# Cross-attention and expert layer on one core: a batch's softmax reciprocals reach the heads' rows by DMA instead of by matmul

## The chip, the cores and the metric

The kernel runs on one core of a Trainium2 chip. The metric is the device time of one execution, in microseconds (us).

## The reference

The reference is one transformer layer. It normalises `x` (4 batches of 256 latents, width 128), attends with 16 heads of 64 to a context (4 batches of 512 rows), adds the result to `x`, and then adds a mixture of 8 expert networks, of which each token takes two. What matters here is the end of the attention:

```
attn = jnp.clip(attn, -11.0, 11.0)
attn = jax.nn.softmax(attn, axis=-1)
out = jnp.einsum('bhns,bhsd->bhnd', attn, v)
out = out.transpose(0, 2, 1, 3).reshape(b, n, INNER)
return out @ Wo + bo
```

The kernel divides late. It computes the unnormalised product of exponentials and values ("PV") per head, and for each head and query the sum of the exponentials. The division is a product with the reciprocal of that sum, which is one number for each head and query, while PV has 64 rows for each head. So the 16 rows of reciprocals of a batch have to be repeated over 64 rows each.

## The kernel before

The attention is cut into 16 units, four for each batch; unit n = 4b + s holds four heads (two pairs) of batch b. Each engine has its program written out by hand in one order, with semaphores between the engines, and all go through slots n = 0 to 15. In slot n, TensorE computes the first half of the scores of unit n, the PV product of unit n-1 (`weigh`, L467), the second half of the scores (L448), the values, queries and keys of the next units (L390 to L392), and what there is of the work per batch. ScalarE takes the exponentials (L747) and copies PV out of PSUM into `o_sb` (`take`, L761). VectorE turns the keys (`rotate_sin` L945, `rotate_cos` L950, `rotate_sum` L958 and L959) and clips the exponentials (L964). GpSimd adds the exponentials over the keys (L1236 into `half_sum`, L1244 into `key_sum`).

The end of batch b-1 is spread over the slots of batch b:

- s = 0: TensorE finishes the sums (`sums`, L481) in PSUM bank 5. VectorE takes the reciprocal in place (L969), splits it in two parts (L971, L972) and writes `recip_parts`.
- s = 1: `spread`, two matmuls of the selector `sel_head` with `recip_parts` (L495), puts the reciprocals of four heads on their 128 x 512 rows in bank 5. VectorE multiplies them with `o_sb` into `o_scaled` (`scale`, L980), and bank 5 is free for the next two matmuls. `spread` 0 stands between PV and the second half of the scores, `spread` 1 behind the scores.
- s = 2: `spread` 2 behind the scores, `spread` 3 at the end of the slot, `scale` 2 and 3.
- s = 3: `project` (L502) multiplies `o_scaled` with the output weights, and `residual` (L988) adds the result to `x`.

`o_sb` has four places, one for each unit of a batch. `take` of unit n therefore waits until `scale` has read the unit four earlier. Batch 3 has no slots behind it: its reciprocals are spread among the first matmuls of the expert part, from n = 4 on. In slots 13 and 14 the first half of the tokens is routed too: TensorE transposes the normalised rows (L396) into bank 4, which is PV's bank, so these transposes wait for `take` of unit 12.

SyncE issues the DMAs, in order, each behind its own waits: the second weights of the experts (L372) wait for a VectorE step of slot 7, and a table (L376) for the split of the last context.

Of the kernel before, what the change touches and what calls it, by code (L numbers as in the profile page):

```python
# [7 lines left out]
F32 = mybir.dt.float32  # L8
# [123 lines left out]
SPLIT_UNIT = (2, 5, 8)  # L132
CLEAR_UNIT = 12
SEL_UNIT = 15
BIAS_UNIT = 3


def build(nc, x, ctx_in, cos_t, sin_t, vecs, wk, wq, wv, wo, bo, router_t, w1_t, b1_t, w2_t, b2, consts, out):
    stack = ExitStack()
    with stack:  # L140
        def sb(name, shape, dt=F32):
            return stack.enter_context(nc.sbuf_tensor(name, shape, dt))

        def sem(name):
            return stack.enter_context(nc.semaphore(name))
# [15 lines left out]
        x_parts = sb("x_parts", [P, 2, 2, NQ], F32R)  # L161
        o_sb = sb("o_sb", [P, PAIRS, NQ])
        o_scaled = sb("o_scaled", [P, PAIRS, NQ])
# [86 lines left out]
        TURN_B = (4, 5, 5, 4, 4)  # L250
        SPREAD_B, SPREAD_LAST_B = (5, 5, 5, 5), (5, 2, 3, 5)
        COMB_B, UP_B, RESULT_B, TURNED_B = (1, 4), (6, 7), (0, 5), (2, 2, 3)
# [132 lines left out]
        def _(pe):  # L385
# [98 lines left out]

            def spread(b, k, banks=SPREAD_B):

                if k == 0:
                    pe.wait_ge(sel_done, 1)
                    pe.wait_ge(recip_done, b + 1)
                again = [j for j in range(k) if banks[j] == banks[k]]  # L490
                if again:
                    pe.wait_ge(scaled_done, b * 4 + again[-1] + 1)
                for pair in (2 * k, 2 * k + 1):
                    dst = bank(banks[k])[:, (pair % 2) * NQ:(pair % 2) * NQ + NQ]
                    ins = mm(dst, sel_head[:, pair, :], recip_parts[:], start=True, stop=True)  # L495
                ins.then_inc(spread_done, 1)
# [43 lines left out]
            def slot(n):  # L540
# [9 lines left out]
                if n:  # L550
                    weigh(n - 1)
                if s == 1 and b:
                    spread(b - 1, 0)
                if s == 3 and b:
# [9 lines left out]
                if n == UNITS - 1:  # L564
                    pe.wait_ge(pv_taken, n)
                    route(0, 2)
                if s in (1, 2) and b:
                    spread(b - 1, s)
                if n + 1 < UNITS:
# [5 lines left out]
                if n + 2 < UNITS:  # L575
# [8 lines left out]
                    keys(n + 2)  # L584
                if s == 2 and b:
                    spread(b - 1, 3)
                if s == 3:
# [88 lines left out]
            for n in range(2, CHUNKS * FT + LAG):  # L676
                if n < CHUNKS * FT:
                    up(n)
                if n == PROJECT_AT + 1:
                    project(B - 1)  # L680
                if n == ROUTE_AT[2]:
                    route(1, 2)
                if n >= LAG:
                    down(n - LAG)
                if n == 2:
                    sums(UNITS - 2)
                    sums(UNITS - 1)
                if n == FT + 1:
                    spread_weights(E)
                if n in SPREAD_AT:  # L690
                    for k in (0, 1, 2) if n == SPREAD_AT[0] else (3,):
                        spread(B - 1, k, SPREAD_LAST_B)
# [8 lines left out]
        def _(act):  # L701
# [53 lines left out]
            def take(n):  # L755
                b, g = divmod(n, G)
                act.wait_ge(pv_done, 2 * n + 2)
                after(act, scaled_done, (b - 1) * 4 + g + 1)
                if n == 0:
                    act.wait_ge(sel_done, 1)  # L760
                copy(flat(o_sb[:, 2 * g:2 * g + 2, :]), bank(PV_B)).then_inc(pv_taken, 1)  # L761

# [137 lines left out]
        def _(dve):  # L900
# [65 lines left out]
            def reciprocals(b):  # L966
                dve.wait_ge(sums_done, b * G + G)
                sums_in = bank(SUM_B)[:, 0:NQ]
                chain.link(v.reciprocal(sums_in, sums_in))  # L969
                after(dve, spread_done, b * 4)  # L970
# [4 lines left out]
            def scale(b, k, banks=SPREAD_B):  # L975
                dve.wait_ge(spread_done, b * 4 + k + 1)
                dve.wait_ge(pv_taken, b * G + k + 1)
                if k == 0:
                    after(dve, y_done, b)
                v.tensor_tensor(flat(o_scaled[:, 2 * k:2 * k + 2, :]), bank(banks[k]),  # L980
                                flat(o_sb[:, 2 * k:2 * k + 2, :]), ALU.mult).then_inc(scaled_done, 1)

# [97 lines left out]
            def slot(n):  # L1080
# [4 lines left out]
                if more:  # L1085
                    rotate_sin(n + 1)
                    rotate_cos(n + 1)
                if s == 1 and b:
                    scale(b - 1, 0)
                if more:  # L1090
                    rotate_sum(n + 1)
# [6 lines left out]
                if n == ROUTE_UNIT[3]:  # L1098
                    route(0, "split")
                if s in (1, 2) and b:  # L1100
                    scale(b - 1, s)
                if n == SEL_UNIT:
# [83 lines left out]
            for n in range(CHUNKS * FT):  # L1186
                if n == SPREAD_AT[0]:
                    scale(B - 1, 0, SPREAD_LAST_B)
                if n == ROUTE_AT[0]:
# [4 lines left out]
                if n == SPREAD_AT[0]:  # L1194
                    for k in (1, 2, 3):
                        scale(B - 1, k, SPREAD_LAST_B)
                if n == PROJECT_AT:
# [148 lines left out]
```

## Time and profile before

| | |
|---|---|
| time, median of 3 runs | 297.32 us (297.16 to 297.39) |
| time of the profiled execution | 296.8 us |
| its span, first to last instruction | 295.0 us |
| TensorE busy | 277.4 us (94%) |
| VectorE busy | 206.6 us (70%) |
| GpSimd busy | 193.4 us (66%) |
| ScalarE busy | 163.8 us (56%) |
| mean granted TensorE clock | 0.986 of full speed |

The span is what the trace covers; the time has 1.8 us more around it. Slots 5 to 14 of the attention lie between 83.8 us and 214.1 us of the span. A share of busy time is a mean over the whole span; what bounds a slot is read from the slot.

### The profile page before, as it was taken

What the parts mean: (1) busy time and instruction counts of PE and PEld (TensorE: products, weight loads), DVE (VectorE), ACT (ScalarE), POOL (GpSimd) and SP (SyncE); (2) the same over time, 40 slices, a digit from 0 to 9 for tenths busy, and PEclk for the clock granted to TensorE, in tenths of its full rate; (3) what the DMA queues carried; (4) which work ended last, traced back from release to release, by engine and by line L of the source; (5) the groups of instructions that cost most, each with busy time, mean ns of one, the idle gap of its engine ahead of it and who ended that gap; (6) DMA issues with size and microseconds to landing.
All of it is one profiled execution on the core that took longest, in us unless ns stands there. A gap on an engine that the chain in (4) does not pass through costs nothing.

```text
span 295.0 us, 6320 instructions
## 1 busy us (share of the span) xinstructions
PE 277.4 (94%) x2522; PEld 213.3 (72%) x2522; DVE 206.6 (70%) x357; ACT 163.8 (56%) x243; POOL 193.4 (66%) x149
## 2 busy tenths in 40 slices
PE   7698999949999999999999999999899999979995
PEld 7586777737777788777768777777677688758883
DVE  5899774495377968468796946699769395874543
ACT  2647976354755453455654344546534663658872
POOL 2325969938576849499395949528683865769882
PEclk9999999968999999999999999999999999999999
DMA  6980000000000000032000000000000000000101
GB/s 215 350 255 0 2 2 1 2 0 2 0 2 1 2 2 0 12 134 72 3 0 2 2 0 2 2 0 2 0 3 0 2 1 2 1 0 0 39 0 36
DMA packets 7613, 8.52 MB, mean 29 GB/s; under 512 B 912, under 2 KB 6432, under 8 KB 7328
## 3 DMA queue, kind: packets, MB, share of 16 engines
q1 hardware_dynamic: 7584, 8.12, 8.8%
q8 instruction: 20, 0.33, 0.5%
q14 instruction: 9, 0.07, 0.1%
HBM read 7.59 MB, written 0.52 MB: 28 GB/s over the span
## 4 chain that ended last, share of the span: by engine, by line
PE 64%; DVE 13%; POOL 12%; issue 6%; ACT 3%; DMA 1%; POOLq 1%; DVEq 0%; ACTq 0%
PE ps L448 17%; PE ps L467 17%; POOL w_split L1304 10%; PE ps L390 7%; PE ps L392 6%; PE ps L391 6%; PE ps L502 4%; PE ps L481 2%; PE ps L396 2%; DVE cT_all L918 2%; POOL rstd L1226 1%; PE ps L495 1%; DVE rope_s L945 1%; DVE ps L969 1%; DVE ps L950 1%
## 5 line engine op out<-in xcount | busy, mean ns | idle before, releaser
L1236 POOL TENSOR_TENSOR half_sum<-e_buf 128x512 f32<-128x512 f32 x64 | 88.0, 1396 | 64.9 <-DVE e_buf L964 64.9
L747 ACT ACTIVATE e_buf<-ps 128x1024 f32<-128x1024 f32 x64 | 64.0, 1027 | 67.3 <-PE ps L448 67.3
L964 DVE TENSOR_SCALAR e_buf<-e_buf 128x1024 f32<-128x1024 f32 x64 | 59.3, 951 | 33.5 <-ACT e_buf L747 33.5
L448 PE MATMUL ps<-q_sb,k_rot 32*128 32x256 f32 x1024 | 64.3, 387 | 3.0 <-DVE k_rot L1159 1.5
L448 PEld LDWEIGHTS ps<-q_sb,k_rot 32*128 32x128 f32 x1024 | 49.4, 184 | 14.5 <-issue 9.6
L467 PE MATMUL ps<-e_buf,v_sb 128*64 128x256 f32 x512 | 58.8, 382 | 0.0
L467 PEld LDWEIGHTS ps<-e_buf,v_sb 128*64 128x64 f32 x512 | 35.3, 137 | 21.5 <-issue 5.3
L1304 POOL TENSOR_TENSOR w_split<-e_buf,w_split 128x512 fp32r<-128x512 f32 x31 | 40.0, 1303 | 11.7 <-ACT w_split L869 8.4
L1244 POOL TENSOR_TENSOR key_sum<-half_sum 128x512 f32<-128x512 f32 x32 | 44.0, 1395 | 1.3
L1173 DVE TENSOR_TENSOR e_buf<-e_buf,ps 128x512 f32<-128x512 f32 x32 | 21.4, 685 | 18.5 <-ACT e_buf L863 12.4
L863 ACT ACTIVATE e_buf<-ps,b_sb 128x512 f32<-128x512 f32 x32 | 21.9, 688 | 7.7 <-PE ps L392 7.6
L869 ACT CAST w_split<-e_buf 128x512 fp32r<-128x512 f32 x32 | 19.7, 614 | 10.8 <-DVE e_buf L1173 10.8
L737 ACT COPY v_sb<-ps 128x512 f32<-128x512 f32 x32 | 18.6, 588 | 7.1 <-PE ps L392 5.2
L390 PE MATMUL ps<-w_split,c_parts 128*128 128x256 f32 x64 | 19.6, 306 | 1.7 <-DVE k_rot L959 1.7
L761 ACT COPY o_sb<-ps 128x512 f32<-128x512 f32 x16 | 9.3, 584 | 18.4 <-PE ps L467 10.7
L980 DVE TENSOR_TENSOR o_scaled<-ps,o_sb 128x512 f32<-128x512 f32 x16 | 10.8, 686 | 11.6 <-PE ps L495 11.6
L391 PE MATMUL ps<-w_split,c_parts 128*128 128x256 f32 x64 | 18.6, 291 | 0.0
L392 PE MATMUL ps<-w_split,c_parts 128*128 128x256 f32 x64 | 18.6, 290 | 0.0
L945 DVE TENSOR_TENSOR rope_s<-ps,sin_sb 128x1024 f32<-128x1024 f32 x15 | 18.2, 1217 | 0.4 <-PE ps L392 0.3
L950 DVE TENSOR_TENSOR ps<-ps,cos_sb 128x1024 f32<-128x1024 f32 x15 | 18.3, 1219 | 0.0
L1226 POOL TENSOR_TENSOR rstd<-var_eps,minus_half 128x4 f32<-128x4 f32 (+3 forms) x6 | 7.8, 1303 | 12.6 <-DVE var_eps L915 12.6
L390 PEld LDWEIGHTS ps<-w_split,c_parts 128*128 128x128 f32 x64 | 12.7, 198 | 4.1 <-DVE k_rot L959 2.5
(128 smaller groups left out, 482.6 us busy)
## 6 DMA issues: line engine op xcount, KB each, us to landing
w_ffn_raw<-w_t SPq DMA_DIRECT2D x2, 1024.0 KB, 5.8
cT_all<-ctx_in SPq DMA_DIRECT2D x1, 768.0 KB, 8.1
e_buf<-wk SPq DMA_DIRECT2D x1, 512.0 KB, 3.9
e_buf<-wq SPq DMA_DIRECT2D x1, 512.0 KB, 4.6
e_buf<-wv SPq DMA_DIRECT2D x1, 512.0 KB, 5.9
o_sb<-consts SPq DMA_DIRECT2D x1, 512.0 KB
wo_sb<-wo SPq DMA_DIRECT2D x1, 512.0 KB
cT_all<-consts SPq DMA_DIRECT2D x1, 512.0 KB, 3.5
```

The source lines that it names most:

```text
L390: mm(dst, w, m, start=start, stop=False)
L391: mm(dst, w_lo, m, start=False, stop=False)
L392: return mm(dst, w, m_lo, start=False, stop=stop)
L448: ins = mm(bank(h)[:, (kt % 2) * NQ:(kt % 2 + 1) * NQ], k_rot[rows, n % 2, half, kt * P:(kt + 1) * P], q_sb[rows, n % 2, half, :], start=( ...
L467: ins = mm(bank(PV_B)[DH * odd:DH * odd + DH, pair * NQ:(pair + 1) * NQ], v_sb[:, n % 2, kt, h * DH:(h + 1) * DH], e_at(n, kt // 2)[:, h, ...
L747: nc.scalar.activation(e_at(n, r)[:, 2 * i:2 * i + 2, :, :].rearrange("p h k q -> p (h k q)"), flat(ps[i][:, :, :]), ACT.Exp, scale=SCALE) ...
L863: nc.scalar.activation(act_out[:, n % BUF, :], bank(UP_B[n % 2]), ACT.Gelu, bias=b1_sb[:, f:f + 1]).then_inc(gelu_done, 1)
L964: v.tensor_scalar(e, e, E_MIN, E_MAX, ALU.max, ALU.min).then_inc(clip_done, 1)
L1173: v.tensor_tensor(mid[:, n % BUF, :], act_out[:, n % BUF, :], bank(COMB_B[n // 2 % 2]), ALU.mult).then_inc(mid_done, 1)
L1236: ins = nc.gpsimd.tensor_tensor(half_sum[:, r, heads, :], e[:, heads, 0, :], e[:, heads, 1, :], ALU.add)
L1244: ins = nc.gpsimd.tensor_tensor(flat(key_sum[:, n % 3, heads, :]), flat(half_sum[:, 0, heads, :]), flat(half_sum[:, 1, heads, :]), ALU.add)
L1304: nc.gpsimd.tensor_tensor(mid_lo[:, n % BUF, :], mid[:, n % BUF, :], mid_hi[:, n % BUF, :].bitcast(F32), ALU.subtract).then_inc(mid_lo_don ...
```

## The change

The matmuls that spread the reciprocals of batches 0, 1 and 2 are gone (24 of L495), and so are the two instructions that split these reciprocals (L971, L972). VectorE now writes the reciprocal into `recip` in SBUF. SyncE stores its 16 rows in a tensor in device memory, `recips`, with four DMAs of four rows of 1 KB, waits for them, and then loads them back with two DMAs, one for the even and one for the odd heads, each of which writes the reciprocals of 8 heads on 64 partitions of `o_scaled` (512 KB each). `scale` multiplies `o_scaled` in place with `o_sb`. All four `scale` of a batch now stand in slot s = 2, two of them between `rotate_cos` and `rotate_sum`. `o_sb` has five places instead of four. Batch 3 is spread by matmuls as before.

```diff
+O_GROUPS = 5
-        o_sb = sb("o_sb", [P, PAIRS, NQ])
+        o_sb = sb("o_sb", [P, 2 * O_GROUPS, NQ])
+        recips = nc.dram_tensor("recips", [B - 1, HEADS, NQ], F32, kind="Internal").ap()
...
+            def spread_reciprocals(b):
+
+                heads = recips[b].rearrange("(g j) q -> j g q", j=GH)
+                sp.wait_ge(recip_done, b + 1)
+                for j in range(GH):
+                    sp.dma_start(heads[j], recip[32 * j:32 * j + G, :]).then_inc(recip_stored, 16)
+                sp.wait_ge(recip_stored, (b + 1) * GH * 16)
+                after(sp, y_done, b)
+                pairs = recips[b].rearrange("(p o) q -> o p q", o=2)
+                for odd in range(2):
+                    sp.dma_start(o_scaled[DH * odd:DH * odd + DH, :, :],
+                                 pairs[odd].partition_broadcast(DH)).then_inc(recip_spread, 16)
...
             sp.dma_start(w_ffn_raw[:], w1_t).then_inc(in_up, 16)
+            spread_reciprocals(0)
             sp.wait_ge(w12_lo_done, 2)
             sp.dma_start(w_ffn_raw[:], w2_t).then_inc(in_down, 16)
+            spread_reciprocals(1)
...
             sp.dma_start(exp_raw, consts[:, C_EXP:C_EXP + E * P]).then_inc(in_exp, 16)
+            spread_reciprocals(2)
...
             def take(n):
-                b, g = divmod(n, G)
                 act.wait_ge(pv_done, 2 * n + 2)
-                after(act, scaled_done, (b - 1) * 4 + g + 1)
+                after(act, scaled_done, n - O_GROUPS + 1)
...
             def reciprocals(b):
                 dve.wait_ge(sums_done, b * G + G)
                 sums_in = bank(SUM_B)[:, 0:NQ]
+                if b < B - 1:
+                    after(dve, recip_stored, b * GH * 16)
+                    v.reciprocal(recip[:], sums_in).then_inc(recip_done, 1)
+                    return
...
+            def scale(b, k):
+
+                at = flat(o_scaled[:, 2 * k:2 * k + 2, :])
+                if k == 0:
+                    dve.wait_ge(recip_spread, (b + 1) * 32)
                 dve.wait_ge(pv_taken, b * G + k + 1)
+                v.tensor_tensor(at, at, o_rows(b * G + k), ALU.mult).then_inc(scaled_done, 1)
...
-                if s == 1 and b:
+                if s == 2 and b:
                     scale(b - 1, 0)
+                    scale(b - 1, 1)
                 if more:
                     rotate_sum(n + 1)
...
-                if s in (1, 2) and b:
-                    scale(b - 1, s)
+                if s == 2 and b:
+                    scale(b - 1, 2)
```

On TensorE, in slot 5 of the program before, the two pairs of L495 stand between PV (L467) and the scores (L448), and between the scores and the values (L390):

```order
L467 MATMUL ps<-e_buf,v_sb 64x256 x7
L495 MATMUL ps<-recip_parts,sel_head 128x256 [waits recip_done,sel_done]
L495 MATMUL ps<-recip_parts,sel_head 128x256
L448 MATMUL ps<-q_sb,k_rot 128x256 [waits exp_done]
L448 MATMUL ps<-q_sb,k_rot 128x256 x15
L495 MATMUL ps<-recip_parts,sel_head 128x256 [waits scaled_done]
L495 MATMUL ps<-recip_parts,sel_head 128x256
L390 MATMUL ps<-w_split,c_parts 128x256 [waits rope_done]
```

In the changed program the four rows of L495 are gone and nothing else in this stretch is moved. On VectorE, from the reciprocal at the end of slot 4 to the turned keys of slot 6, the program before reads:

```order
L969 RECIPROCAL ps<-ps 128x256 [waits sums_done]
L971 CAST recip_hi<-ps 128x256 [waits dve_chain]
L972 SCALAR_TENSOR_TENSOR recip_parts<-recip_hi,sel_sum_minus,ps 128x256 [waits dve_chain]
L945 TENSOR_TENSOR rope_s<-ps,sin_sb 128x1024 [waits rope_done,k_filled]
L950 TENSOR_TENSOR ps<-ps,cos_sb 128x1024
L980 TENSOR_TENSOR o_scaled<-ps,o_sb 128x512 [waits pv_taken,spread_done]
L958 TENSOR_TENSOR k_rot<-ps,rope_s 128x512 [waits k_cos,k_sin,scores_done]
L959 TENSOR_TENSOR k_rot<-ps,rope_s 128x512
L964 TENSOR_SCALAR e_buf<-e_buf 128x1024 [waits exp_done] x2
L980 TENSOR_TENSOR o_scaled<-ps,o_sb 128x512 [waits pv_taken,spread_done]
```

The changed program has, from slot 6's `rotate_sin` (L963 there) to its last clip (L982 there):

```order
L963 TENSOR_TENSOR rope_s<-ps,sin_sb 128x1024 [waits rope_done,k_filled]
L968 TENSOR_TENSOR ps<-ps,cos_sb 128x1024
L1002 TENSOR_TENSOR o_scaled<-o_scaled,o_sb 128x512 [waits pv_taken,recip_spread]
L1002 TENSOR_TENSOR o_scaled<-o_scaled,o_sb 128x512 [waits pv_taken]
L976 TENSOR_TENSOR k_rot<-ps,rope_s 128x512 [waits k_cos,k_sin,scores_done]
L977 TENSOR_TENSOR k_rot<-ps,rope_s 128x512
L982 TENSOR_SCALAR e_buf<-e_buf 128x1024 [waits exp_done] x2
L1002 TENSOR_TENSOR o_scaled<-o_scaled,o_sb 128x512 [waits pv_taken]
L982 TENSOR_SCALAR e_buf<-e_buf 128x1024 [waits exp_done]
L1002 TENSOR_TENSOR o_scaled<-o_scaled,o_sb 128x512 [waits pv_taken]
L982 TENSOR_SCALAR e_buf<-e_buf 128x1024 [waits exp_done]
```

The `scale` that stood in slot 5 now stand in slot 6, and both operands of each lie in SBUF; the first of them waits for the two broadcast DMAs. On SyncE's queue six DMAs of batch 1 now stand between the second expert weights and the table:

```order
L395 DMA w_ffn_raw<-w_t 128x2048 [waits w12_lo_done]
L360 DMA recips<-recip 4x256 [waits recip_done]
L360 DMA recips<-recip 4x256 x3
L365 DMA o_scaled<-recips 64x8x256 [waits y_done,recip_stored]
L365 DMA o_scaled<-recips 64x8x256
L400 DMA cT_all<-consts 128x1024 [waits c_hi_done,split_done]
```

Before, the weights and the table followed each other directly.

## Rows read from the trace of the kernel before

**Rows 1.** The page's first part: busy time, share of the span, instructions.
```profile
PE 277.4 (94%) x2522; PEld 213.3 (72%) x2522; DVE 206.6 (70%) x357; ACT 163.8 (56%) x243; POOL 193.4 (66%) x149
```

**Rows 2.** Windows of slots 6 and 13: length, then busy time per engine, clock, DMA.
```profile
95.96:107.88 11.92, 11.91 (x125) 9.15 (x125) 8.71 (x9) 7.07 (x9) 8.12 (x7) 1.00 0.01 1
189.17:202.06 12.89, 12.62 (x130) 9.49 (x129) 12.49 (x18) 6.04 (x8) 7.13 (x6) 1.00 0.01 1
```

**Rows 3.** Timeline, slots 12 to 15: [idle before it <- what ended the idle time].
```profile
188.13 1.76 DVE L969 RECIPROCAL ps<-ps 128x256 f32<-128x256 f32 x1
190.78 3.06 DVE L918 TENSOR_SCALAR cT_all<-x_all,mv,rstd 128x128 f32<-128x128 f32 x4
196.03 0.67 DVE L980 TENSOR_TENSOR o_scaled<-ps,o_sb 128x512 f32<-128x512 f32 x1
196.79 0.59 ACT L761 COPY o_sb<-ps 128x512 f32<-128x512 f32 x1 [3.60 <-DVE o_scaled L980]
197.43 0.66 PE L396 MATMUL ps<-ident,cT_all 128*128 128x128 f32 x4 [0.27 <-ACT o_sb L761]
...
214.06 2.01 PE L448 MATMUL ps<-q_sb,k_rot 32*128 32x256 f32 x32 [1.46 <-ACT e_buf L747]
```

**Rows 4.** Timeline, TensorE, slots 8 and 9: start, length, engine, line, operation.
```profile
131.58 0.38 PE L390 MATMUL ps<-w_split,c_parts 128*128 128x256 f32 x1
131.81 0.28 PE L391 MATMUL ps<-w_split,c_parts 128*128 128x256 f32 x1
...
142.04 0.50 PE L495 MATMUL ps<-recip_parts,sel_head 128*128 128x256 f32 x2
142.47 2.01 PE L448 MATMUL ps<-q_sb,k_rot 32*128 32x256 f32 x32
144.41 0.50 PE L495 MATMUL ps<-recip_parts,sel_head 128*128 128x256 f32 x2
144.75 0.28 PE L390 MATMUL ps<-w_split,c_parts 128*128 128x256 f32 x1
144.88 0.28 PE L391 MATMUL ps<-w_split,c_parts 128*128 128x256 f32 x1
```

**Rows 5.** Timeline, VectorE and TensorE, slots 4 to 10.
```profile
82.87 1.76 DVE L969 RECIPROCAL ps<-ps 128x256 f32<-128x256 f32 x1
97.68 1.22 DVE L950 TENSOR_TENSOR ps<-ps,cos_sb 128x1024 f32<-128x1024 f32 x1
99.64 0.68 DVE L959 TENSOR_TENSOR k_rot<-ps,rope_s 128x512 f32<-128x512 f32 x1
103.44 0.50 PE L495 MATMUL ps<-recip_parts,sel_head 128*128 128x256 f32 x2
...
135.47 1.75 DVE L969 RECIPROCAL ps<-ps 128x256 f32<-128x256 f32 x1
151.48 1.22 DVE L950 TENSOR_TENSOR ps<-ps,cos_sb 128x1024 f32<-128x1024 f32 x1
153.44 0.68 DVE L959 TENSOR_TENSOR k_rot<-ps,rope_s 128x512 f32<-128x512 f32 x1
156.11 0.50 PE L495 MATMUL ps<-recip_parts,sel_head 128*128 128x256 f32 x2
```

**Rows 6.** By line: issue of a small broadcast; landings of 1 MB loads, then output stores.
```profile
L368 SPq DMA_DIRECT2D bo_sb<-bo x1: 1240/1240/1240, 11.8 to 11.8; - x1
...
DMA to landing us min/median/max: 4.9/5.8/6.7
...
DMA to landing us min/median/max: 1.9/1.9/2.3
```

**Rows 7.** By line, durations ns min/median/max; and GpSimd's timeline beside L1053 of VectorE.
```profile
L980 DVE TENSOR_TENSOR o_scaled<-ps,o_sb x16: 671/688/693, 89.9 to 241.0; 128x512 f32<-128x512 f32 x16
...
L1014 DVE TENSOR_TENSOR w_split<-xT_all,w_split x2: 677/986/1294, 208.8 to 258.2; 128x512 fp32r<-128x512 f32 x2
...
109.36 3.44 POOL L1236 TENSOR_TENSOR half_sum<-e_buf 128x512 f32<-128x512 f32 x2 [3.94 <-DVE e_buf L964]
```

More of the change, by code:

```diff
@@ L203, in build, with o_rows @@
         x_rows = xT_all[:].rearrange("p a (t d) -> p (a t) d", d=D)
+        def o_rows(n):
+            at = 2 * (n % O_GROUPS)
+            return flat(o_sb[:, at:at + 2, :])
         def e_at(n, r):
@@ L250, in build @@
         TURN_B = (4, 5, 5, 4, 4)
-        SPREAD_B, SPREAD_LAST_B = (5, 5, 5, 5), (5, 2, 3, 5)
+        SPREAD_LAST_B = (5, 2, 3, 5)
         COMB_B, UP_B, RESULT_B, TURNED_B = (1, 4), (6, 7), (0, 5), (2, 2, 3)
@@ L306, in build @@
         scaled_done = sem("scaled_done")
+        recip_stored = sem("recip_stored")
+        recip_spread = sem("recip_spread")
         y_done = sem("y_done")
@@ L483, in sums, with spread @@
                 ins.then_inc(sums_done, 1)
-            def spread(b, k, banks=SPREAD_B):
+            def spread(k):
                 if k == 0:
                     pe.wait_ge(sel_done, 1)
-                    pe.wait_ge(recip_done, b + 1)
-                again = [j for j in range(k) if banks[j] == banks[k]]
+                    pe.wait_ge(recip_done, B)
+                again = [j for j in range(k) if SPREAD_LAST_B[j] == SPREAD_LAST_B[k]]
                 if again:
-                    pe.wait_ge(scaled_done, b * 4 + again[-1] + 1)
+                    pe.wait_ge(scaled_done, (B - 1) * 4 + again[-1] + 1)
                 for pair in (2 * k, 2 * k + 1):
-                    dst = bank(banks[k])[:, (pair % 2) * NQ:(pair % 2) * NQ + NQ]
+                    dst = bank(SPREAD_LAST_B[k])[:, (pair % 2) * NQ:(pair % 2) * NQ + NQ]
                     ins = mm(dst, sel_head[:, pair, :], recip_parts[:], start=True, stop=True)
@@ L551, in slot @@
                     weigh(n - 1)
-                if s == 1 and b:
-                    spread(b - 1, 0)
                 if s == 3 and b:
@@ L566, in slot @@
                     route(0, 2)
-                if s in (1, 2) and b:
-                    spread(b - 1, s)
                 if n + 1 < UNITS:
@@ L584, in slot @@
                     keys(n + 2)
-                if s == 2 and b:
-                    spread(b - 1, 3)
                 if s == 3:
@@ L691, in _ @@
                     for k in (0, 1, 2) if n == SPREAD_AT[0] else (3,):
-                        spread(B - 1, k, SPREAD_LAST_B)
+                        spread(k)
                 if n in ROUTE_AT[:2]:
@@ L755, in take @@
             def take(n):
-                b, g = divmod(n, G)
                 act.wait_ge(pv_done, 2 * n + 2)
-                after(act, scaled_done, (b - 1) * 4 + g + 1)
+                after(act, scaled_done, n - O_GROUPS + 1)
                 if n == 0:
                     act.wait_ge(sel_done, 1)
-                copy(flat(o_sb[:, 2 * g:2 * g + 2, :]), bank(PV_B)).then_inc(pv_taken, 1)
+                copy(o_rows(n), bank(PV_B)).then_inc(pv_taken, 1)
             def route(r, part):
@@ L973, in reciprocals, with scale_last @@
                                        ALU.add).then_inc(recip_done, 1)
-            def scale(b, k, banks=SPREAD_B):
-                dve.wait_ge(spread_done, b * 4 + k + 1)
+            def scale(b, k):
+                at = flat(o_scaled[:, 2 * k:2 * k + 2, :])
+                if k == 0:
+                    dve.wait_ge(recip_spread, (b + 1) * 32)
                 dve.wait_ge(pv_taken, b * G + k + 1)
+                v.tensor_tensor(at, at, o_rows(b * G + k), ALU.mult).then_inc(scaled_done, 1)
+            def scale_last(k):
+                dve.wait_ge(spread_done, k + 1)
+                dve.wait_ge(pv_taken, (B - 1) * G + k + 1)
                 if k == 0:
-                    after(dve, y_done, b)
-                v.tensor_tensor(flat(o_scaled[:, 2 * k:2 * k + 2, :]), bank(banks[k]),
-                                flat(o_sb[:, 2 * k:2 * k + 2, :]), ALU.mult).then_inc(scaled_done, 1)
+                    dve.wait_ge(y_done, B - 1)
+                v.tensor_tensor(flat(o_scaled[:, 2 * k:2 * k + 2, :]), bank(SPREAD_LAST_B[k]),
+                                o_rows((B - 1) * G + k), ALU.mult).then_inc(scaled_done, 1)
             def residual(b):
@@ L1087, in slot @@
                     rotate_cos(n + 1)
-                if s == 1 and b:
+                if s == 2 and b:
                     scale(b - 1, 0)
+                    scale(b - 1, 1)
                 if more:
@@ L1099, in slot @@
                     route(0, "split")
-                if s in (1, 2) and b:
-                    scale(b - 1, s)
+                if s == 2 and b:
+                    scale(b - 1, 2)
                 if n == SEL_UNIT:
@@ L1187, in _ @@
                 if n == SPREAD_AT[0]:
-                    scale(B - 1, 0, SPREAD_LAST_B)
+                    scale_last(0)
                 if n == ROUTE_AT[0]:
@@ L1195, in _ @@
                     for k in (1, 2, 3):
-                        scale(B - 1, k, SPREAD_LAST_B)
+                        scale_last(k)
                 if n == PROJECT_AT:
```

1 line of the change is left out of this document (removed).

## The prediction, made before the run

> **What bounds the kernel now.** I read the shares first: TensorE is busy for 277.4 us of 295.0, every other engine for 70% or less [rows 1]. That is a mean, so I cut the attention at the starts of its slots, where the change lies. In slot 6 TensorE is busy for 11.91 us of 11.92 at the full clock, and VectorE, ScalarE and GpSimd have 3 to 5 us to spare [rows 2]. There the order of the matmuls is the time, and what is taken out of that order shortens the kernel unless something else comes in late. Slot 13 is different: it lasts 12.89 us and VectorE is busy for 12.49 of them [rows 2]. The timeline shows the reader a chain there: VectorE's reciprocal and its two followers, four normalisations, the turning of keys, `scale` at 196.03, for which ScalarE has waited 3.60 us, ScalarE's copy at 196.79, and only then TensorE's transposes at 197.43 [rows 3].
>
> **What is removed on TensorE.** The ends of matmuls in a trace overlap the next ones, so I go by starts. The first pair of spreads starts at 142.04 and the scores behind it at 142.47: 0.43 us. The second pair takes 144.41 to 144.75, which is 0.34, but the matmul behind it is then followed after 0.13 us, where without a spread (slot 8) the first one behind the scores takes 0.23 (131.58 to 131.81) [rows 4]. So taking it away gives 0.34 - 0.10 = 0.24 us. I count the pairs of the slot s = 2 the same, since one stands behind the scores too and the other again at a change between the two kinds of matmul. A batch gives 0.43 + 3 x 0.24 = 1.15 us, batches 0 and 1 together 2.30 us.
>
> For batch 2 the pairs fall in slots 13 and 14. In slot 13, 0.43 + 0.24 go. The copy of PV no longer waits for `scale`, as the fifth buffer lets it run once unit 8 is scaled, so the wait of 0.27 us before the transposes goes as well [rows 3]. VectorE's part is shorter by the two splitting instructions (from the end of the reciprocal, 188.13 + 1.76 = 189.89, to 190.78: 0.89 us) and by two `scale` (1.3 us), so it follows TensorE and doesn't hold it up again: all told 0.9 to 1.1 us, I take 1.0. In slot 14 the first pair stands ahead of the values, whose copies ScalarE makes before the exponentials for which TensorE waits 1.46 us at 214.06 [rows 3]; it gives its 0.24. The last pair runs inside that wait and gives nothing. Batch 2: 1.2 us. Sum: 2.30 + 1.2 = 3.5 us.
>
> **What is added: the way through memory.** It starts at the end of the reciprocal and must end when `scale` 0 comes up behind `rotate_cos`. For batch 0 that is from 82.87 + 1.76 = 84.63 to 97.68 + 1.22 = 98.90, less the 0.67 us by which slot 5 gets shorter: 13.6 us. For batch 1, from 135.47 + 1.75 = 137.22 to 151.48 + 1.22 = 152.70 less 0.67: 14.8 us [rows 5]. Batch 2 I take to be like these. In that time SyncE issues four stores, waits for the last, and issues two loads. No row has such a load. Low bound: a store lands in 1.9 us and 1 MB in 4.9 [rows 6]; with six issues at no time beside it this is 6.8 us. High bound: all six issues at 1.24 us, as the one small broadcast of before, 2.3 us for the store, and each half as slow as the slowest whole megabyte, one behind the other, 6.7 us twice [rows 6]: 7.4 + 2.3 + 13.4 = 23.1 us. I take 11 us: the halves together are one megabyte, so 5.8 us, the store 2.3, and issues of under 0.5 us each. That is hidden, with some 2.6 us to spare. The second expert weights go out at the end of slot 7 and land 6.7 us later at most [rows 6], a slot ahead of batch 1's stores; the table is now queued behind batch 1's loads but isn't used before slot 12. Neither costs anything. If the landing came after 13.6 us, VectorE would stand ahead of `rotate_sum`, the turned keys would be late, and then TensorE's values.
>
> The Trainium skill (DMA: Bandwidth & Descriptors, on the anatomy of one DMA) says that each DMA carries some 2 us that don't depend on its size, mostly the confirmation of the write, heaviest for device memory. An estimate by it is 2 us for the stores, 2 us and 2.4 us for the megabyte, 6.4 us before issues; the output stores' 1.9 us agree.
>
> **What is moved on VectorE.** Twelve multiplications go from PSUM and SBUF to SBUF alone. Before they took 671 to 693 ns. The nearest row for two SBUF operands is L1014, which took 677 ns once and 1294 ns the other time, when GpSimd was at work [rows 7]. So each costs between 0 and 0.61 us more, and GpSimd gets slower in turn: its pair of additions took 3.44 us beside such an instruction [rows 7]. Two of them now stand ahead of the turned keys. Slot 6: the keys are ready at 99.64 + 0.68 = 100.32 before; now 0.67 earlier and 1.3 to 2.5 later, 100.9 to 102.2; TensorE's values need them at 103.44 - 0.67 = 102.8, which still holds. Slot 10: 154.12 becomes 154.7 to 156.0, needed at 156.11 - 0.67 = 155.4 [rows 5]: a new wait of 0 to 0.6 us, of which I take 0.2. In slot 14 the transposed tokens' matmuls stand ahead of the values too and give more room. VectorE's total in the slots s = 2 stays under the slot: 8.71 in slot 6 [rows 2], 1.4 for two more `scale`, up to 1.2 if both are stretched, makes 11.3 of 11.5 us. The two later `scale` used to wait for matmuls and no longer do, which gives some of it back.
>
> The Trainium skill (SBUF — State Buffer, on who interferes with whom) speaks against this move: VectorE with two SBUF inputs contends with a GpSimd instruction that reads SBUF, with one input it doesn't. By it all twelve could be stretched, as by the row's 1294 ns. The sum by the short row would be 3.5 us, by the long one 2.9.
>
> **Sum.** 3.5 - 0.2 = 3.3 us. Behind slot 14 the work is the same and is only moved to the left. The span goes from 295.0 to 291.7 and the profiled execution from 296.8 to 293.5; the median of the runs shown is 0.52 above it, so 297.32 - 3.3 = 294.0 us.
>
> **The rivals.**
> - *The loads land late, and the kernel gets slower* (12%). The place is VectorE's `scale` 0 in slots 6, 10 and 14. Both halves read the same 16 KB again and again and write only 64 partitions, which no row of before shows at any rate. With landing after D us, TensorE waits for D - 13.6 - 1.8 in slot 6 and D - 14.8 - 0.7 in slot 10 (the room behind each: 102.8 - 100.9 and 155.4 - 154.7); slot 14 I count like slot 6, though the router's matmuls give it more room. At D = 16.6 the three are 3.5 us and cancel the gain; beyond that each microsecond costs three. At 18.4 us (six issues at 0.45, a store of 2.3, 6.7 us twice) they sum to 3.0 + 2.9 + 3.0 = 8.9 us, and the time is 297.3 - 3.5 + 8.9 = 302.7 us. Against it: the megabyte of before at 4.9 to 6.7 us.
> - *VectorE and GpSimd hold each other up* (15%). All of the twelve stretched, the clips behind them late, the whole 0.6 us in slot 10 and as much in slots 6 and 14 and in the PV product behind each: 1 to 2.4 us of the gain go, 294.8 to 296.4 us. For it: 11.3 of 11.5 us above.
> - *The removed matmuls lay in shade* (5%), and the time stays within 0.6 us of 297.3. Against it: TensorE without a gap in slot 6.
> - *The forecast* (68%): a gain of 2.5 to 4.3 us, 293.0 to 294.8.
>
> **How the numbers follow.** 0.2% of the time is 0.6 us, about what a measurement can tell from no change. Faster: 68 + 15 = 83%. Same: 5%. Slower: 12%. The range reaches from the forecast's low end over the second rival, 293.0 to 296.7 us; that leaves out the slower case and most of the unchanged one. The forecast's own range is 293.0 to 294.8.
>
> **What would show it.** Right: slot 6 at 11.4 to 11.5 us instead of 11.9; no wait of TensorE for the turned keys above 0.6 us; the transposes of slot 13 without a wait; the loads landing within 11 us or so of the reciprocal; `scale` at 0.7 to 1.3 us. Wrong: VectorE idle before `scale` 0 of a batch with a DMA as what ends it, or TensorE waiting for L976 or L977's keys in slots 6, 10 and 14. The prediction fails mainly by the broadcast's rate, which I had to infer.

## The result, and the profile after

The changed kernel takes 294.15 us (median of 4 runs, 294.10 to 294.35) where the kernel before took 297.36: a ratio of 0.988, with a 95% interval of 0.984 to 0.992. A second comparison (`after_again` below) gave 294.62 against 297.23, ratio 0.991 (0.988 to 0.994). 294.0 us were predicted. The span fell from 295.0 to 292.3 us.

The page of the changed kernel, its line of busy times, its clock, and what moved by DMA (the numbers of the fourth line are bytes moved in 40 equal slices):

```profile
PE 273.8 (94%) x2498; PEld 209.8 (72%) x2498; DVE 208.2 (71%) x351; ACT 163.4 (56%) x243; POOL 195.9 (67%) x149
...
PEclk9999999998999999999999999999999999999999
DMA  6980000000006000030900000060000000000101
GB/s 204 346 276 0 2 2 1 2 0 2 0 4 145 2 2 0 10 138 2 220 0 2 0 2 2 2 146 2 0 2 0 3 1 0 3 0 0 36 3 36
...
o_scaled<-recips SPq DMA_DIRECT2D x6, 512.0 KB, 6.0
```

Against [rows 1], TensorE has 24 matmuls and 3.6 us of busy time less; VectorE is busy for 1.6 us more, although it lost six instructions. Three new blocks of DMA stand in the slices around 90, 140 and 190 us.

The windows of slots 6, 13 and 14 (length, then busy time of TensorE, its weight loads, VectorE, ScalarE, GpSimd, then clock and DMA):

```profile
95.22:106.69 11.47, 11.46 (x122) 8.56 (x121) 10.53 (x13) 6.95 (x9) 9.18 (x6) 1.00 0.01 1
186.81:199.22 12.41, 12.12 (x125) 8.96 (x125) 12.07 (x14) 6.14 (x8) 7.01 (x6) 1.00 0.41 87
199.22:210.99 11.77, 10.08 (x118) 7.71 (x117) 11.77 (x13) 6.16 (x8) 9.23 (x7) 1.00 0.01 1
```

Slot 6 is 0.45 us shorter than in [rows 2] and still full on TensorE. Slot 13 is only 0.48 shorter, and VectorE is still busy for nearly all of it. In slot 14 VectorE now has no idle time at all.

All slots of TensorE, from the starts of their first scores in the timelines, with the part from the last PV product to the end. Slots with equal work agree between executions to 0.02 us (slot 3, which isn't in the table, excepted), which makes them a finer measure than the times of whole runs:

| kernel | 5 | 6 | 9 | 10 | 13 | 14 | 15 | rest |
|---|---|---|---|---|---|---|---|---|
| before | 12.13 | 11.92 | 12.12 | 11.93 | 12.89 | 12.00 | 14.37 | 66.57 |
| changed | 11.45 | 11.47 | 11.45 | 11.47 | 12.41 | 11.77 | 14.46 | 66.85 |
| after_again | 11.45 | 11.47 | 11.45 | 11.47 | 12.40 | 11.77 | 14.48 | 66.92 |
| matmuls_back | 12.12 | 11.94 | 12.13 | 11.94 | 12.50 | 12.00 | 14.38 | 68.06* |
| five_buffers | 12.12 | 11.94 | 12.12 | 11.92 | 12.89 | 12.00 | 14.37 | 67.94* |
| first_pair_back | 11.88 | 11.46 | 11.88 | 11.45 | 12.41 | 11.77 | 14.46 | 66.87 |
| norm_early | 11.45 | 11.47 | 11.45 | 11.46 | 11.83 | 11.77 | 14.37 | 67.93* |
| norm_early_again | 11.47 | 11.44 | 11.46 | 11.45 | 11.85 | 11.76 | 14.38 | 67.92* |
| both_moves | 11.45 | 11.47 | 11.45 | 11.46 | 11.83 | 11.76 | 14.68 | 66.58 |
| norm_early_behind | 11.45 | 11.47 | 11.45 | 11.46 | 11.83 | 11.76 | 14.37 | 66.64 |
| loads_twice | 11.45 | 12.47 | 11.46 | 12.94 | 12.40 | 11.76 | 15.96 | 66.89 |

A star marks executions in which TensorE's granted clock fell in the middle of the expert part (0.79 on average over 8 us); more of this at the end.

So the gain up to slot 15 is 0.68 + 0.45 + 0.67 + 0.46 + 0.48 + 0.23 = 2.97 us, and with a net 0.1 us from the slots that aren't in the table, and 0.09 lost in slot 15, the last PV product starts 2.98 us earlier (228.43 and 225.45). Of this 0.28 is lost in the rest, 66.57 against 66.85.

The way through memory for batch 0, on SyncE's queue, and the DMA's rate in slices of 0.3 us of the stretch 84 to 96:

```profile
84.59 1.27 SPq L360 DMA_DIRECT2D recips<-recip  x4
86.85 1.32 SPq L365 DMA_DIRECT2D o_scaled<-recips  x2
...
GB/s 0 0 0 0 14 14 10 10 7 0 0 0 0 0 123 280 362 253 201 229 219 208 215 239 236 225 215 212 164 120 24 0 0 0 0 0 0 0 0 0
```

The reciprocal ends at 82.81 + 1.75 = 84.56. The stores are issued in 1.27 us and confirmed at 86.85; the loads end in slice 31, at 93.3. That is 8.8 us. VectorE's timeline shows when they are wanted:

```profile
82.81 1.75 DVE L989 RECIPROCAL recip<-ps 128x256 f32<-128x256 f32 x1
...
96.47 1.22 DVE L968 TENSOR_TENSOR ps<-ps,cos_sb 128x1024 f32<-128x1024 f32 x1
97.60 2.45 DVE L1002 TENSOR_TENSOR o_scaled<-o_scaled,o_sb 128x512 f32<-128x512 f32 x2
...
100.58 0.68 DVE L977 TENSOR_TENSOR k_rot<-ps,rope_s 128x512 f32<-128x512 f32 x1
...
104.68 1.78 DVE L1002 TENSOR_TENSOR o_scaled<-o_scaled,o_sb 128x512 f32<-128x512 f32 x1
```

The first multiplication comes at 97.60, 13.0 us after the reciprocal, with no wait in front of it. The pair takes 2.45 us instead of 1.3. The keys are ready at 101.26, and TensorE's values start at 102.71 without a wait.

### The profile page after: what moved, and what is told of

It reads as the page before. It is cut to its first block, busy times and chain, and to the rows that moved or that the text cites. A ratio compares the mean times of both kernels' runs of the same rounds, so it can differ in the third digit from the quotient of the medians.

```text
span 292.3 us, 6272 instructions
## 1 busy us (share of the span) xinstructions
PE 273.8 (94%) x2498; PEld 209.8 (72%) x2498; DVE 208.2 (71%) x351; ACT 163.4 (56%) x243; POOL 195.9 (67%) x149
## 4 chain that ended last, share of the span: by engine, by line
PE 47%; POOL 25%; issue 13%; DVE 10%; ACT 2%; DMA 1%; POOLq 1%; DVEq 0%; ACTq 0%
PE ps L473 13%; PE ps L492 12%; POOL w_split L1334 10%; POOL half_sum L1266 9%; PE ps L415 6%; POOL key_sum L1274 5%; PE ps L417 5%; PE ps L416 5%; PE ps L527 3%; PE ps L506 2%; POOL rstd L1256 1%; PE ps L421 1%; DMA cT_all<-ctx_in 1%; DVE stats L925 1%; DVE rope_s L963 1%
## 5 line engine op out<-in xcount | busy, mean ns | idle before, releaser
L982 DVE TENSOR_SCALAR e_buf<-e_buf 128x1024 f32<-128x1024 f32 x64 | 56.4, 906 | 40.3 <-ACT e_buf L766 40.3
L1274 POOL TENSOR_TENSOR key_sum<-half_sum 128x512 f32<-128x512 f32 x32 | 44.9, 1423 | 1.3
L415 PE MATMUL ps<-w_split,c_parts 128*128 128x256 f32 x64 | 20.2, 316 | 2.3 <-DVE k_rot L977 2.3
L416 PE MATMUL ps<-w_split,c_parts 128*128 128x256 f32 x64 | 18.6, 290 | 0.0
L417 PE MATMUL ps<-w_split,c_parts 128*128 128x256 f32 x64 | 18.6, 290 | 0.0
L963 DVE TENSOR_TENSOR rope_s<-ps,sin_sb 128x1024 f32<-128x1024 f32 x15 | 18.1, 1209 | 0.3
L527 PEld LDWEIGHTS ps<-wo_sb,o_scaled 128*128 128x128 f32 x128 | 14.7, 192 | 1.2 <-issue 1.2
```

Source lines behind the costliest of these rows:

```text
L415: mm(dst, w, m, start=start, stop=False)
L416: mm(dst, w_lo, m, start=False, stop=False)
L417: return mm(dst, w, m_lo, start=False, stop=stop)
L527: ins = mm(bank(SUM_B)[:, t * D:(t + 1) * D], o_scaled[:, pair, t * P:(t + 1) * P], wo_sb[:, pair, :], start=(pair == 0), stop=(pair == PA ...
L982: v.tensor_scalar(e, e, E_MIN, E_MAX, ALU.max, ALU.min).then_inc(clip_done, 1)
L1274: ins = nc.gpsimd.tensor_tensor(flat(key_sum[:, n % 3, heads, :]), flat(half_sum[:, 0, heads, :]), flat(half_sum[:, 1, heads, :]), ALU.add)
```

## The experiments

**The changed kernel again.**

> The changed kernel, timed once more in five rounds beside the kernel before, for a narrower interval. All theories: 294.1 to 294.3 us, 3.1 to 3.2 us under the kernel before.

Measured: 294.62 us (294.05 to 295.18), against 297.23. Its slots are those of the first trace to 0.02 us (table). The difference of the medians, 2.6 us, is less than expected. The profiled executions of the two traces of the changed kernel differ by 1.1 us (spans of 292.3 and 293.4), and 1.07 of it lies in slot 3 (19.10 and 20.17 us), where TensorE's clock falls; the last section shows it.

**The matmuls put back, read by nobody.**

```diff
+            def idle_spread(b, k):
+                if k == 0:
+                    pe.wait_ge(recip_done, b + 1)
+                for pair in (2 * k, 2 * k + 1):
+                    mm(bank(SUM_B)[:, (pair % 2) * NQ:(pair % 2) * NQ + NQ], sel_head[:, pair, :], recip_hi[:],
+                       start=True, stop=True)
...
+                if s == 1 and b:
+                    idle_spread(b - 1, 0)
...
+                if s in (1, 2) and b:
+                    idle_spread(b - 1, s)
...
+                if s == 2 and b:
+                    idle_spread(b - 1, 3)
```

> The changed kernel with the 24 matmuls put back at their old places; they multiply the selector with an array of zeros into bank 5, and nobody reads them. Theory A (the gain is the time in which TensorE issued these matmuls): slots 5, 6, 9 and 10 get back their old length, 2.3 us, and slots 13 and 14, where VectorE now ends last, 0.3 to 0.9 us: 296.7 to 297.4 us. Theory B (the gain came from ScalarE's copy and VectorE no longer waiting for the spread): at most 1 us comes back, 294.2 to 295.2 us.

Measured: 297.14 us, ratio to the kernel before 1.000 (0.997 to 1.003). Theory B is out as the main cause. The windows of slots 5 and 6:

```profile
84.87:96.99 12.12, 12.12 (x125) 9.10 (x125) 7.93 (x9) 6.94 (x10) 9.63 (x8) 1.00 0.39 89
96.99:108.93 11.94, 11.93 (x125) 9.17 (x124) 11.01 (x14) 7.07 (x9) 9.19 (x7) 1.00 0.01 1
```

With the DMAs and the moved multiplications in place, the matmuls alone bring back the old lengths. They cost 2.29 us in slots 5, 6, 9 and 10, 0.10 in slot 13 and 0.23 in slot 14, 2.62 of the 2.97 us gained up to slot 15. The other 0.39 us, slot 13 at 12.50 instead of 12.89, don't come back: what was left out of VectorE's chain there (the two splitting instructions and a `scale`) accounts for them by the timelines, though no run tests it alone. They are too small to see in the median of whole runs.

**The fifth buffer alone, in the kernel before.**

```diff
-        o_sb = sb("o_sb", [P, PAIRS, NQ])
+        o_sb = sb("o_sb", [P, 2 * 5, NQ])
...
-                after(act, scaled_done, (b - 1) * 4 + g + 1)
+                after(act, scaled_done, n - 5 + 1)
```

> The kernel before with the fifth place in o_sb alone: matmuls, splits and scales as before. Theory A (the buffer only frees the transposes of slot 13): slot 13 gets from 12.89 to between 12.5 and 12.9 us, since VectorE's chain still sets the keys there; all other slots keep their length to 0.02 us; 296.9 to 297.3 us. Theory B (the buffer, not the matmuls, made the gain): slots 5 and 6 fall below 12.13 and 11.92 us, and the time below 296 us.

Measured: 297.50 us against 296.99, ratio 0.999 (0.996 to 1.003); slot 13 at 12.89, as before. ScalarE's copy is early now, and the slot doesn't care:

```profile
195.96 0.59 ACT L760 COPY o_sb<-ps 128x512 f32<-128x512 f32 x1 [1.64 <-PE ps L467]
198.36 0.67 DVE L958 TENSOR_TENSOR k_rot<-ps,rope_s 128x512 f32<-128x512 f32 x1
198.22 0.66 PE L396 MATMUL ps<-ident,cT_all 128*128 128x128 f32 x4
```

The transposes start 7.92 us into the slot instead of 8.26. But the keys of the next unit end at 199.03, and the values start at 199.08, 8.78 us into the slot. The wait of 0.27 us in [rows 3] was not the last one of the slot.

**Only the first pair put back.** The edit is the first of the three calls of `idle_spread` above.

> The changed kernel with only the first pair of each batch put back (6 matmuls between PV and the scores, of zeros, read by nobody). Theory A (the first pair costs 0.43 us, each later pair 0.24): slots 5 and 9 get from 11.45 to 11.88 us, slot 6 and 10 stay at 11.47; together with slot 13 about 1 us, 295.1 to 295.4 us. Rival (all four pairs cost the same): slots 5 and 9 at 11.74.

Measured: 295.41 us (294.80 to 296.06), ratio 0.993 (0.991 to 0.996).

```profile
83.54:95.42 11.88, 11.88 (x123) 8.84 (x122) 7.91 (x9) 6.83 (x10) 9.61 (x8) 1.00 0.40 92
187.49:199.90 12.41, 12.31 (x127) 9.25 (x127) 12.05 (x14) 6.14 (x8) 7.01 (x6) 1.00 0.37 87
```

Slot 5 is longer by exactly 0.43 us. Slot 13 isn't longer at all: its TensorE is busier by 0.19 us and idle by as much less, so the matmuls are hidden there behind VectorE. The expectation had counted some 0.15 us for slot 13.

**The normalisations moved out of slot 13's chain.**

```diff
                 clip(n, 0, 1)
+                if n == ROUTE_UNIT[1]:
+                    route(0, "norm")
...
-                if n == ROUTE_UNIT[1]:
-                    route(0, "norm")
```

> The changed kernel, with VectorE's four normalisations of slot 12 moved from behind the reciprocal to a gap of 3.3 us ahead of the slot's last two clips. Theory C (slot 13 kept half of its gain back because VectorE, its normalisations stretched beside GpSimd, still ended last there): TensorE's waits in slot 13 go, slot 13 gets from 12.41 to 11.7 to 11.9 us; the time falls by 0.5 us if TensorE sets the end, 293.6 us, and by 0 if slot 14's VectorE does. Theory D (slot 13 is long for TensorE's own sake): slot 13 and the time stay, 294.2 us.

Measured: 293.93 us (292.94 to 296.39), ratio 0.991 (0.988 to 0.994). In the changed kernel, slot 13 reads:

```profile
187.44 3.93 DVE L936 TENSOR_SCALAR cT_all<-x_all,mv,rstd 128x128 f32<-128x128 f32 x4
188.53 2.50 POOL L1274 TENSOR_TENSOR key_sum<-half_sum 128x512 f32<-128x512 f32 x2
194.38 0.68 DVE L977 TENSOR_TENSOR k_rot<-ps,rope_s 128x512 f32<-128x512 f32 x1
195.12 0.39 PE L415 MATMUL ps<-w_split,c_parts 128*128 128x256 f32 x1 [0.17 <-DVE k_rot L977]
196.18 0.69 DVE L1039 COPY xT_all<-ps 128x512 f32<-128x512 f32 x1
196.92 0.39 PE L415 MATMUL ps<-x_parts,w_split 128*128 128x256 f32 x1
```

The four normalisations take 3.93 us, where they took 3.06 in [rows 3]. They give back what the two removed instructions saved (0.89 us), and TensorE waits twice, for the keys at 195.12 and for the copy L1039 at 196.92. In norm_early:

```profile
180.96 3.03 DVE L936 TENSOR_SCALAR cT_all<-x_all,mv,rstd 128x128 f32<-128x128 f32 x4 [0.31 <-POOL rstd L1256]
...
191.37 0.68 DVE L977 TENSOR_TENSOR k_rot<-ps,rope_s 128x512 f32<-128x512 f32 x1
...
187.70:199.53 11.83, 11.83 (x125) 8.94 (x124) 7.38 (x10) 6.14 (x8) 6.65 (x6) 1.00 0.42 91
```

The keys are 3 us earlier, TensorE has no gap, and slot 13 is 0.58 us shorter than in the changed kernel. Theory C holds in the slot. The median is 0.3 us above the 293.6 expected. It is 0.7 us lower than that of `after_again`, measured beside it, its lowest run 1.1 lower (292.94 and 294.05); the intervals overlap.

**The last routing steps moved too.**

```diff
                     route(0, "choose")
-                    route(0, "weigh")
...
+                if n == ROUTE_UNIT[3] + 1:
+                    route(0, "weigh")
                 if s == 3 and b:
                     residual(b - 1)
```

> norm_early, and in addition the last steps of the routing (which wait 2.2 us for a power on GpSimd) moved from the end of VectorE's slot 14 behind the first two clips of slot 15, so that GpSimd gets the exponentials of the last unit earlier. Theory E (of the 3.07 us that TensorE gained up to slot 15, 0.4 were lost behind it because VectorE and GpSimd came later by their own chain): the time falls by 0.5 us for slot 13 and 0.3 to 0.5 us for slot 15, to 293.2 to 293.4 us. Theory F (the rest of the kernel only varies from run to run): no more than norm_early, 293.6 us.

Measured: 294.87 us (293.49 to 295.82), ratio 0.993 (0.991 to 0.995), where 293.2 to 293.4 were expected. The rest is 66.58 us, as theory E has it, but slot 15 is 14.68, 0.31 longer than with norm_early: TensorE waits 0.23 us there for the transposes of the weights, which now come late. It is no gain over norm_early, and the expectation had left this cost out.

**norm_early again, and with the multiplications behind the keys.**

```diff
-                if s == 2 and b:
-                    scale(b - 1, 0)
-                    scale(b - 1, 1)
                 if more:
                     rotate_sum(n + 1)
+                if s == 2 and b:
+                    scale(b - 1, 0)
+                    scale(b - 1, 1)
```

> norm_early once more, to have the part behind slot 15 without a fall of TensorE's clock. Theory C, carried on (with the normalisations out of the way, VectorE and GpSimd are no longer last at the entry of the expert part): slot 13 at 11.83 us, and from the last PV product to the end 66.6 us, as in the kernel before, not 66.9 as in the changed kernel. Median 293.5 to 294.0 us, lowest run near 292.9.

> norm_early, with the first two multiplications of slots 6, 10 and 14 behind the turned keys instead of ahead of them. Theory H (in slots 6 and 10 the keys have 1.45 and 0.54 us of room behind the stretched multiplications, so their place costs nothing): all slots keep their length to 0.02 us. Rival (TensorE's values wait for the keys now and then, or the clips, which now come behind two stretched multiplications, get late for PV): slots 6, 7, 10, 11 or 14 change by 0.1 us or more.

Measured: 293.89 us (292.87 to 295.54) and 293.54 us (292.92 to 295.59), against 297.15; ratios 0.988 (0.984 to 0.991) and 0.987 (0.984 to 0.991). All slots of norm_early_behind but slot 3 are those of norm_early to 0.02 us: theory H holds. The rest of norm_early_again was again run in part at a lower clock, so the 66.6 us expected of it were not seen in it; norm_early_behind shows them, 66.64. The entry of the expert part on GpSimd, and TensorE's sums of the last unit, in the kernel before, in the changed kernel, and in norm_early_behind:

```profile
230.83 2.51 POOL L1244 TENSOR_TENSOR key_sum<-half_sum 128x512 f32<-128x512 f32 x2
233.41 1.07 PE L481 MATMUL ps<-key_sum,sel_sum_minus 128*32 128x256 f32 x16
234.06 2.54 POOL L1304 TENSOR_TENSOR w_split<-e_buf,w_split 128x512 fp32r<-128x512 f32 x2 [0.72 <-ACT w_split L869]
```
```profile
228.56 2.53 POOL L1274 TENSOR_TENSOR key_sum<-half_sum 128x512 f32<-128x512 f32 x2
230.41 1.36 PE L506 MATMUL ps<-key_sum,sel_sum_minus 128*32 128x256 f32 x16
231.08 2.54 POOL L1334 TENSOR_TENSOR w_split<-e_buf,w_split 128x512 fp32r<-128x512 f32 x2
```
```profile
227.78 2.52 POOL L1274 TENSOR_TENSOR key_sum<-half_sum 128x512 f32<-128x512 f32 x2
230.04 1.07 PE L506 MATMUL ps<-key_sum,sel_sum_minus 128*32 128x256 f32 x16
230.70 2.54 POOL L1334 TENSOR_TENSOR w_split<-e_buf,w_split 128x512 fp32r<-128x512 f32 x2 [0.39 <-ACT w_split L887]
```

Before, GpSimd was idle for 0.72 us ahead of its first step of the expert part, waiting for ScalarE. In the changed kernel its additions end at the start of this step: VectorE and GpSimd had moved by 2.3 us only, 228.24 to 225.98 at the last unit's first addition. The step itself isn't late, it starts 5.63 us behind the last PV product in both kernels. What is late are TensorE's sums, which read the last of these additions: they take 1.36 us instead of 1.07, and the matmuls behind them follow later. GpSimd's second step of the expert part then starts 10.47 us behind the last PV product (235.92) where it started 10.19 behind it before (238.62): 0.28 us, the whole loss. With the normalisations out of the way the idle time is back, the sums take 1.07 us again, the second step starts 10.19 us behind the last PV product (235.25), and the rest has its old length to 0.07 us.

**The loads made twice, and three times.**

```diff
+                for again in range(2):
+                    if again:
+                        sp.wait_ge(recip_spread, (2 * b + again) * 32)
                     for odd in range(2):
...
-                    dve.wait_ge(recip_spread, (b + 1) * 32)
+                    dve.wait_ge(recip_spread, (b + 1) * 64)
```

> The changed kernel with each batch's two loads made twice, the second time behind the landing of the first, with the same values. By the trace of the changed kernel the loads land 8.8 us after the reciprocal; VectorE comes to the first scale 13.0, 14.1 and 14.5 us after it, and TensorE has 1.45, 0.54 and 1.7 us more. The second landing is then at about 15.3 us. Theory G (what is late beyond this room is paid in full, what isn't is free): slot 6 longer by 0.8 us, slot 10 by 0.7, slot 14 by 0 to 0.8: 295.7 to 296.5 us. Rival (a DMA's writes slow VectorE or TensorE while they run): slots 5 and 9, where all landings lie, get longer too.

> As loads_twice, with the loads made three times, so that they land at about 21.8 us. Theory G: slot 6 longer by 7.4 us, slot 10 by 7.2, slot 14 by 5.5 to 7: 314 to 316 us, slower than the kernel before; this prices the first rival of the prediction. Rival (queued work behind the stall overlaps with it, so that a late microsecond costs less than one): under 310 us.

Measured: 299.09 us (ratio 1.008, 1.005 to 1.012) and 325.52 us (ratio 1.092, 1.084 to 1.099). VectorE in slot 6 of loads_twice, then VectorE and TensorE in slot 6 of loads_thrice with the windows around that wait:

```profile
101.88 1.29 DVE L1005 TENSOR_TENSOR o_scaled<-o_scaled,o_sb 128x512 f32<-128x512 f32 x2 [3.46 <-DMA o_scaled<-recips]
```
```profile
109.14 1.29 DVE L1005 TENSOR_TENSOR o_scaled<-o_scaled,o_sb 128x512 f32<-128x512 f32 x2 [11.33 <-DMA o_scaled<-recips]
111.69 0.58 PE L418 MATMUL ps<-w_split,c_parts 128*128 128x256 f32 x1 [8.79 <-DVE k_rot L980]
...
103.00:111.00 8.00, 0.00 (x0) 0.00 (x0) 1.86 (x4) 1.08 (x2) 0.00 (x0) 0.69 0.62 131
111.00:117.40 6.40, 5.71 (x24) 5.17 (x24) 6.40 (x9) 3.01 (x5) 3.35 (x2) 0.59 0.00 0
```

Loads made twice are late by 3.46 us in slot 6, and the slot is longer by 1.00 us: the room in front of TensorE was 2.5 us, not 1.45, since multiplications that start so late find GpSimd idle (its additions have ended at 101.13) and take 1.29 us instead of 2.45. Slot 10 is longer by 1.47. Slot 14 keeps its length and slot 15 pays instead, 15.96 us for 14.46: the last PV product waits 0.96 us for VectorE's clip. The sum, 4.0 us, is about twice what was expected: the second landing came at 16.6 us and not at 15.3, and slot 15 was not in the reckoning.

The rival of this run, that a DMA's writes slow the engines while they run, isn't tested by slots 5 and 9 here. The second megabyte goes out behind the landing of the first and falls mostly into slots 6 and 10. Slot 5 of `matmuls_back`, shown above, tests it better for TensorE: it has the old matmuls and lasts 12.12 us with 89 GB/s moved, where the kernel before lasted 12.13 us with 2 GB/s. Slots 5 and 6 of loads_twice, and slot 5 of the kernel before:

```profile
84.49:95.94 11.45, 11.45 (x121) 8.56 (x121) 8.37 (x9) 6.83 (x10) 9.64 (x8) 1.00 0.42 95
95.94:108.41 12.47, 11.53 (x122) 8.56 (x121) 8.91 (x12) 7.06 (x9) 7.78 (x6) 1.00 0.39 85
```
```profile
83.83:95.96 12.13, 12.13 (x126) 9.10 (x125) 9.67 (x13) 6.94 (x10) 9.09 (x8) 1.00 0.01 2
```

Loads made three times cost 10.6 us in slot 6, 10.1 in slot 10 and 9.4 in slot 14, where 7.4, 7.2 and 5.5 to 7 were expected; they landed 24.4 us behind the reciprocal and not 21.8. In slot 6 TensorE's wait is 8.79 us, less than the slot's 10.6: behind the wait its granted clock is 0.59 of full speed, so mostly its lower level (1.2 of 2.4 GHz) in that window. This long wait cost more than itself. Both misses are of size; that late loads are paid by TensorE is shown.

## Why the prediction was right, and where not

- **What bounds the kernel: right.** Put back alone, the matmuls restore slots 5, 6, 9, 10 and 14, and within the noise the time of the kernel before (ratio 1.000, 0.997 to 1.003).
- **The price of the matmuls: right.** 0.43 + 3 x 0.24 = 1.15 us for a batch were predicted; slots 5 and 6 gave 0.68 + 0.45 = 1.13, slots 9 and 10 the same, and the matmuls put back cost 1.14 and 1.15. The first pair's 0.43 us was measured alone. The starts of matmuls gave this, not their durations: a pair lasts 0.50 us in [rows 4], which would make 2.0 us for a batch.
- **Slot 13: wrong by half.** 0.9 to 1.1 us were predicted, 0.48 came. The step that failed is that VectorE's part is shorter and follows TensorE. Its four normalisations took 0.87 us longer than before, beside GpSimd's additions, and the wait of 0.27 us for the copy was worth nothing by itself: the fifth buffer alone leaves the slot at 12.89. By the order of the programs it is needed for the new place of the multiplications (unit 4's copy, in slot 5, would otherwise wait for a `scale` of slot 6); no run leaves it out. With the normalisations elsewhere the slot gives 1.06 us. That GpSimd stretched them is read from the timelines (3.93 us with three of its additions beside them, 3.06 and 3.03 with two) and not shown by a run that takes GpSimd's work away. A rival stands untested: in the changed kernel batch 2's DMAs run beside these normalisations too (stores from 187.55), and norm_early moves them away from both. Against it, single normalisations took up to 1405 ns in the kernel before, which has no such DMAs.
- **Slot 14: right in size** (0.23 for 0.24), but VectorE became full there, which I had worked out for slot 6 only.
- **Behind slot 14: wrong by 0.3 us.** "The same work, only moved to the left" held for TensorE. VectorE and GpSimd, with twelve multiplications of 1.26 us on average where 0.69 was the mean before, moved by 2.3 us only, where TensorE moved by 2.98. TensorE's sums of the last unit then waited for GpSimd's last addition, and 0.28 us were lost.
- **The way through memory: right, and too high.** 11 us were taken, 8.8 measured; the bounds were 6.8 and 23.1. The two halves together took 6.5 us (86.85 to 93.3), near the 5.8 of the value taken and far from the 13.4 of the high bound; the rate was 200 to 240 GB/s for most of it. Beside the window of 13.0 us this leaves 4.2. The estimate by the Trainium skill (DMA: Bandwidth & Descriptors, on the anatomy of one DMA, which is that of a DMA issued by GpSimd) was 6.4 us before issues. The stores, with their issue, took 2.3 us (84.59 to 86.85) for its 2; the two loads took 6.5 us, more than its 4.4, and the measurement decides.
- **Contention on VectorE: present, and hidden where I looked.** Minimum 676, median 1353 and maximum 1781 ns for the twelve multiplications; the high bound of 1294 ns was too low. The rule in the Trainium skill (SBUF — State Buffer, on who interferes with whom), that two SBUF inputs contend with a GpSimd instruction that reads SBUF, agrees with this trace: a pair took 2.45 us beside GpSimd's additions, and 1.29 in loads_twice with GpSimd idle. The prediction's other half of it, that with one input VectorE doesn't contend, left out that the section excepts VectorE's 2-port modes. Taken without the exception it misses here: the normalisations and the clips have one tensor as input, and took up to 1430 ns (a normalisation that else took 334) and 1.75 us (a clip that else took 0.68). The new wait of 0 to 0.6 us in slot 10, of which I took 0.2, didn't come: the slot is 0.46 us shorter, as slot 6. VectorE came into the slot earlier than I had reckoned, since slot 9 had lost its own work.
- **The slower rival** was priced at 3.5 us for a landing at 16.6 us. loads_twice landed at 16.6 us and cost 4.0: its mechanism is real and its price near. The split wasn't foreseen: 1.0, 1.5 and 0 us in slots 6, 10 and 14 for 1.2, 1.1 and 1.2, and 1.5 in slot 15, for which nothing was counted.

The total came out closer than its parts: the losses in slot 13 (0.5 us) and behind slot 14 (0.3 us) stand against the wait in slot 10 that didn't come (0.2 us), and the two profiled spans differ by 2.7 us where 3.3 were forecast, while the medians of the first comparison differ by 3.2 and those of the second by 2.6. That 294.0 us came so near to 294.15 is therefore in part luck: the saved work was over-estimated by 0.6 us, and the executions of the first comparison scattered in the forecast's favour.

## What to carry to other kernels

On a full TensorE, price a matmul by the distance between starts with and without it, since its duration overlaps its neighbours and a change between kinds costs too. A value that is needed a slot later can go through device memory, if what is behind it on the waiting engine is priced as well. When the engine that was second gets new contention, follow it to the next stage: it can be late there although no slot showed a wait.

## What the runs showed of the hardware

The stretch in which TensorE runs at its lower clock varies between executions. In slot 3 TensorE waits 3.8 to 3.9 us for ScalarE, and the slot, with the same work, lasted from 19.03 to 20.23 us in these traces. In the kernel before and the second trace of the changed kernel (length, busy times, then the mean granted clock as the third number from the end), each with a matmul of the same shape late in the slot:

```profile
51.79:71.03 19.24, 15.01 (x141) 11.26 (x141) 11.79 (x28) 8.77 (x14) 12.94 (x9) 0.82 0.00 1
68.78 0.40 PE L391 MATMUL ps<-c_parts,w_split 128*128 128x512 f32 x1
```
```profile
51.83:72.00 20.17, 15.60 (x142) 11.68 (x141) 11.79 (x28) 8.76 (x14) 13.86 (x10) 0.83 0.00 1
69.13 0.63 PE L416 MATMUL ps<-c_parts,w_split 128*128 128x512 f32 x1
```

The means over the slot are alike, and mislead. In the first trace the clock fell while TensorE still waited (0.82 on average from 59 to 63 us, 1.00 in the second) and was back at full speed for this matmul; in the second it fell later and came back later, and this matmul and its next two neighbours took 0.61 to 0.63 us. The starred rows of the table show the same in the expert part, behind waits of 1.27 and 0.61 us, at a cost of 1.3 us; the other rows have the same waits and no such fall. What decides between them stays open. Between the traces here this makes most of the spread, and it is why differences of half a microsecond were read from slots.

The broadcast loads moved at 200 to 240 GB/s for most of their time (up to 362 at their start), where the megabyte of expert weights in the kernel before moved at 369 to 471. Its DMA rate from 124 to 140 us, in slices of 0.4 us (the second group is the table):

```profile
GB/s 0 0 0 328 0 205 471 430 410 369 369 41 0 0 0 0 0 0 41 0 0 0 72 92 133 451 369 195 0 0 20 0 0 0 0 0 0 0 0 0
```

Whether the repeated source or the 64 partitions of each load's destination make this half rate was not tried.
